# Router choices made by quarters inside the logits block, and list hits laid out with the batch's columns innermost

## The chip, the cores and the metric

The kernel runs on one core of a Trainium2 chip. The metric is device time in microseconds (us) of one launch, the median of several runs. PE is TensorE, DVE is VectorE, ACT is ScalarE, POOL is GpSimd, SP is SyncE, which here issues most DMAs.

## What is computed

One decoder layer on 8192 tokens of width 256: self-attention, cross-attention, and a mixture of experts, each followed by a layer norm. The part that matters here is the router:

```python
cap = int(math.ceil(CF * N / E))            # N = 8192 tokens, E = 8 experts: 1229
probs = jax.nn.softmax(x @ Wr + br, axis=-1)
gates, ids = jax.lax.top_k(probs, K)        # K = 2
rank = jnp.arange(M) - starts[s_ids]
valid = rank < cap                          # each expert keeps its cap largest gates
disp_tok = jnp.zeros((E * cap + 1,), jnp.int32).at[pos].set(s_tok)[:E * cap]
```

The tokens of each list are then gathered, run through that expert's two matrices, scaled by their gate and added back.

## The kernel before

The program is a row of blocks, each with one instruction stream per engine and a barrier at its end: attention_layers, logits_block, route_block, experts_block. A wait on a semaphore holds its engine's stream in order.

**logits_block** (L853) makes the logits of 64 tiles of 128 tokens, in 16 groups of NB = 4 tiles. For group g PE transposes the 4 tiles (L924, lg_T), ACT copies them out of PSUM as the high part (L949), DVE subtracts to make the low part (L968, both in lg_xT), PE multiplies by the router's weights (L903, lg_L), ACT adds the bias (L942), PE transposes back (L913, lg_B), and DVE sums high and low into logits (L958, take). PE's stream is software pipelined: T(g), L(g-1), B(g-2). The product L(g-1) waits for DVE's subtraction of g-1; T(g) waits for that of g-2. SP loads group g once T(g-4) is done.

**route_block** (L976) begins with the choices, on all 64 tiles at once (128x512 elements): largest logit subtracted (L1178, L1179), exp on ACT (L1098), division (L1181 to L1183), the two largest probabilities with their experts (L1188 to L1198), and the kept gates (L1199 to L1201), which SP stores to DRAM. Four operations write the gates by runs (L1205), PE transposes them (L1130), DVE copies them to gt (L1210) and takes their high half (L1212). Each DVE operation is linked to the next by a semaphore. Then 15 steps find each expert's threshold (L1220 to L1235: two counts on DVE, one on ACT, one small matmul). Scans and a transpose give each choice its slot.

The slots are turned into lists by 8 batches of 16 columns, the **hits**. DVE compares: hit_row (L1286, 128x1280) and hit_lane (L1288, 128x2048), both 16-bit. hit_row is multiplied by the token's tag into tagged, by ACT as 16 small activations for six batches (L1119), by DVE for batches 3 and 7 (L1292). PE sums 16 products per batch (L1155). The buffers are a ring of 4. After the last batch DVE makes the ids (L1298 to L1307), POOL gathers the rows (L1339), PE transposes them (L1161), and experts_block follows.

## Time and profile before

| what | us |
|---|---|
| three runs | 1593.59, 1595.56, 1596.47 |
| median | 1595.56 |
| the profiled execution, its own time | 1598.71 |
| its span in the trace | 1597.0 |
| PE, DVE, ACT, POOL busy | 1412.9, 1029.9, 1012.3, 617.8 |

The page cuts the span into 40 slices of 40 us. PE is busy for nine tenths or more of nearly every slice, except from about 910 to 1090 us, where its digits fall to 6, 8, 2, 1, 2, 7 and the granted clock to 9, 8, 6, 5, 5, 8. That is the stretch of logits_block and route_block; the change lies in it.

### The profile page before, as it was taken

To read this page: it belongs to the slowest core of one execution; us is meant where nothing else is said; L and a number is where in the kernel's file an instruction comes from. 1 tells how busy PE (TensorE), PEld (TensorE's weight loads), DVE (VectorE), ACT (ScalarE), POOL (GpSimd) and SP (SyncE) were. 2 spreads that over 40 slices of the span, in tenths; PEclk is the share of its full clock that TensorE was granted. 3 is DMA by queue.
4 is the path that set the end of the run, shared out by engine and by line. 5 is a ranking of instruction groups with operands and counts; after the bars stand their busy time and mean duration, and the time that the engine had idled before them with its cause. 6 is when DMAs were issued, how large, how long until landed. Compare 5 with 4: busy or idle time off the path is not lost. (4 is left out here: it accounts for less than half of the span.)

```text
span 1597.0 us, 43845 instructions
## 1 busy us (share of the span) xinstructions
PE 1412.9 (88%) x17886; PEld 1187.4 (74%) x17886; DVE 1029.9 (64%) x2261; ACT 1012.3 (63%) x1550; POOL 617.8 (39%) x688
## 2 busy tenths in 40 slices
PE   8999999999999999999999682127999999999990
PEld 5777777777777777777777551027999999999980
DVE  5666666666677777777777547894454454454583
ACT  4677777777777777777777453165565565565563
POOL 2644444454542323232222100013455455455486
PEclk9999999999999999999999986558999999999995
DMA  6022222121122222222221363003443443443365
GB/s 193 22 62 62 62 62 61 49 65 51 61 62 68 81 78 76 64 81 81 81 81 42 92 195 70 0 7 103 96 88 60 96 104 49 99 102 51 93 237 184
DMA packets 115144, 130.73 MB, mean 82 GB/s; under 512 B 26651, under 2 KB 97085, under 8 KB 114945
## 3 DMA queue, kind: packets, MB, share of 16 engines
q1 hardware_dynamic: 100288, 106.18, 21.6%
q0 software_dynamic: 14656, 21.74, 7.8%
q8 instruction: 144, 2.36, 0.6%
q14 instruction: 56, 0.45, 0.1%
HBM read 83.73 MB, written 44.16 MB: 80 GB/s over the span
## 5 line engine op out<-in xcount | busy, mean ns | idle before, releaser
L527 ACT ACTIVATE at_pr<-at_A 128x2048 f32<-128x2048 f32 x128 | 240.7, 1881 | 145.7 <-PE at_A L347 145.7
L622 DVE TENSOR_REDUCE at_mx<-at_A 128x12 f32<-128x1536 f32 x128 | 224.7, 1755 | 57.5 <-PE at_A L312 53.8
L767 POOL TENSOR_SCALAR_AFFINE_SELECT at_pr<-at_pr 128x2048 f32<-128x2048 f32 x64 | 128.4, 2007 | 205.3 <-ACT at_pr L527 205.2
L1849 POOL DMA_INDIRECT total<-ex_o,ids x70 | 116.0, 1657 | 190.8 <-DVE ex_o L1777 175.9
L1718 DVE TENSOR_TENSOR ex_hT<-ex_h,ex_hT 128x384 fp32r<-128x384 f32 (+1 forms) x192 | 113.2, 589 | 97.9 <-ACT ex_hT L1651 81.7
L658 DVE TENSOR_TENSOR at_oT<-at_C,at_oT 128x512 fp32r<-128x512 f32 x64 | 44.3, 692 | 165.0 <-ACT at_oT L540 165.0
L347 PE MATMUL at_A<-at_qp,at_kt 32*128 32x256 f32 x2048 | 139.8, 388 | 0.0
L362 PE MATMUL at_C<-at_pr,at_v 128*32 128x128 f32 x4096 | 138.3, 276 | 1.0 <-ACT at_oq L534 1.0
L1650 ACT ACTIVATE ex_h<-ex_U,ex_b 128x384 f32<-128x384 f32 (+1 forms) x192 | 116.6, 607 | 33.1 <-PE ex_U L35 27.9
L362 PEld LDWEIGHTS at_C<-at_pr,at_v 128*32 128x32 f32 x4096 | 104.0, 109 | 43.3 <-issue 42.1
L35 PE MATMUL ex_U<-ex_xT,ex_w_even 128*128 128x384 f32 (+1 forms) x576 | 114.1, 357 | 5.1 <-PEq L992 4.0
L35 PE MATMUL ex_D<-ex_w_even,ex_hT 128*128 128x256 f32 (+1 forms) x960 | 117.3, 281 | 1.1 <-DVE ex_raw L1772 0.9
L35 PEld LDWEIGHTS ex_D<-ex_w_even,ex_hT 128*128 128x128 f32 (+1 forms) x960 | 115.1, 184 | 2.8 <-DVE ex_raw L1772 2.3
L774 POOL TENSOR_SCALAR at_shift<-at_mv 128x2 f32<-128x2 f32 x64 | 14.6, 228 | 264.9 <-DVE at_mv L686 262.4
L35 PE MATMUL ex_D<-ex_w_odd,ex_hT 128*128 128x256 f32 (+1 forms) x960 | 116.6, 281 | 0.3
L1625 ACT CAST ex_xT<-ex_T 128x384 fp32r<-128x384 f32 (+1 forms) x46 | 20.9, 507 | 150.6 <-PE ex_T L1569 150.6
L35 PEld LDWEIGHTS ex_D<-ex_w_odd,ex_hT 128*128 128x128 f32 (+1 forms) x960 | 115.1, 184 | 1.4 <-DVE ex_raw L1772 0.9
L1651 ACT ACTIVATE ex_hT<-ex_U,ex_b 128x384 fp32r<-128x384 f32 (+1 forms) x192 | 115.1, 599 | 0.0
L35 PEld LDWEIGHTS ex_U<-ex_xT,ex_w_even 128*128 128x128 f32 x576 | 105.2, 192 | 10.3 <-issue 4.4
L35 PE MATMUL ex_U<-ex_xT,ex_w_odd 128*128 128x384 f32 (+1 forms) x576 | 110.9, 351 | 0.0
L35 PE MATMUL at_B<-at_wo,at_oT 128*128 128x256 f32 x768 | 107.8, 290 | 1.4 <-DVE at_oT L658 1.4
L35 PE MATMUL at_B<-at_wv,at_sT 128*128 128x256 f32 x768 | 106.7, 288 | 0.0
(245 smaller groups left out, 3069.7 us busy)
## 6 DMA issues: line engine op xcount, KB each, us to landing
ex_w_in<-in_w SPq DMA_DIRECT2D x16, 1024.0 KB
at_turned<-in_x_turned SPq DMA_DIRECT2D x16, 512.0 KB, 4.7
at_x<-in_x SPq DMA_DIRECT2D x16, 512.0 KB, 4.1
x<-at_y SPq DMA_DIRECT2D x32, 256.0 KB, 2.4
at_x<-x SPq DMA_DIRECT2D x16, 512.0 KB, 4.0
at_turned<-in_ctx_turned SPq DMA_DIRECT2D x16, 512.0 KB, 4.7
rows<-at_y SPq DMA_DIRECT2D x32, 256.0 KB, 2.2
total<-at_y SPq DMA_DIRECT2D x32, 256.0 KB, 3.3
```

What stands on the lines that cost most here:

```text
L35: last = nc.tensor.matmul(out, pick_l(left, a), pick_r(right, b), start=(start and n == 0), stop=(stop and n == 2))
L347: last = nc.tensor.matmul(A[:, i, n, :, :], kt[rows, g % 2, half, tok], qp[rows, g % 2, half, :, tok], start=False, stop=(n == 1), skip_gr ...
L362: last = nc.tensor.matmul(b[32 * j:32 * j + VW, (2 * n + quad) * P:(2 * n + quad + 1) * P], v[:, g % 2, 2 * np_ + n, half * HEADS_HALF + 4 ...
L527: nc.scalar.activation(pr[:, k % 2].rearrange("p i n a q -> p (i n a q)"), A[:].rearrange("p i n a q -> p (i n a q)"), ACT.Exp).then_inc(e ...
L622: nc.vector.tensor_reduce(mx[:, k % 2, 0:12], A[:, 0:3].rearrange("p i n a k -> p (i n a) k"), AX, ALU.max).then_inc(max_done, 1)
L658: nc.vector.tensor_tensor(oT[:, u % 2, 1].rearrange("p t n -> p (t n)"), C[1][:, :], oT[:, u % 2, 0].rearrange("p t n -> p (t n)").bitcast ...
L767: nc.gpsimd.affine_select(out=t, in_=t, compare_op=ALU.is_ge, fill=0.0, base=0, pattern=[[0, 16], [1, P]], channel_multiplier=-1).then_inc ...
L1625: nc.scalar.copy(xT[:, par(j, ch), 0, half, :widths[ch]], T[half][:, 0:widths[ch]]).then_inc(x_hi, 1)
L1650: nc.scalar.activation(h[:, m % HR, 0:n], U[m % UP][:, 0:n], ACT.Silu, bias=b1[:, j, m:m + 1])
L1651: nc.scalar.activation(hT[:, par(j, ch), 0, m, 0:n], U[m % UP][:, 0:n], ACT.Silu, bias=b1[:, j, m:m + 1]).then_inc(u_done, 1)
L1718: nc.vector.tensor_tensor(hT[:, par(j, ch), 1, m, 0:n], h[:, m % HR, 0:n], hT[:, par(j, ch), 0, m, 0:n].bitcast(FP32), ALU.subtract).then_ ...
L1849: nc.gpsimd.indirect_dma_start(sum_dram, bass.IndirectOffsetOnAxis(ap=ids[0:n, e, at:at + 1], axis=0), o[0:n, pr, b, :], None, bounds_chec ...
```

## The change

- The choices move from route_block into logits_block, in four quarters of 16 tiles (four groups). Quarters 0 to 2 are worked on inside the loop over groups: DVE does subtract_largest at g = 5, 9, 13, divide and the first choice at g = 6, 10, 14, the second choice and keep_gates at g = 7, 11, 15, always behind that group's subtraction and take. Quarter 3 follows after the last take. ACT does each quarter's exp behind add_bias. PE's transpose of the runs and the copy to gt also move there. first and second become 16-bit.
- SP loads three constants and stores two blocks of zeros first in logits_block, and stores the gates in four pieces at its end. In route_block ACT's conversion of the first expert's weights comes after the steps, and some of POOL's memsets stand behind its first signal.
- hit_row, hit_lane and tagged have the batch's 16 columns innermost, and iota_h is spread to 128x2048 by ACT, so that DVE's operands there are 16-bit with step one. PE and ACT now read one column of the batch at a step of 16 elements (32 bytes).
- ACT makes the tags of batches 0, 2 and 4, DVE those of 1, 3, 5, 6 and 7.
- In experts_block rstd and shift become views of mv.

```diff
+            for dst, name in ((iota8, "iota8"), (same, "same_expert"), (limits, "limits")):
+                sp.dma_start(dst[:], consts[name]).then_inc(zeroed, 16)
+            sp.wait_ge(wr_ready, 1)
+            sp.dma_start(rows_dram[groups * G:groups * G + P, :], zero[:]).then_inc(zeroed, 16)
+            sp.dma_start(sum_dram[groups * G:groups * G + P, :], zero[:, 0:D]).then_inc(zeroed, 16)
             for g in range(LOADS, groups):
                 sp.wait_ge(t_full, g - LOADS + 1)
                 sp.dma_start(x2[:, g % LOADS], rows_dram[g * G:(g + 1) * G, 0:D]
                              .rearrange("(b p) n -> p b n", p=P)).then_inc(x_loaded[g % LOADS], 16)
-            sp.wait_ge(zero_made, 1)
-            sp.dma_start(rows_dram[groups * G:groups * G + P, :], zero[:]).then_inc(zeroed, 16)
-            sp.dma_start(sum_dram[groups * G:groups * G + P, :], zero[:, 0:D]).then_inc(zeroed, 16)
-            sp.wait_ge(zeroed, 32)
+            sp.wait_ge(zeroed, 80)
+            for k in range(tiles // QUARTER):
+                sp.wait_ge(gates_made, k + 1)
+                sp.dma_start(rows_dram[k * QUARTER * P:(k + 1) * QUARTER * P, D:D + E].rearrange("(t p) e -> p t e", p=P),
+                             logits[:, k * QUARTER:(k + 1) * QUARTER, :]).then_inc(gates_stored, 16)
...
+            pe.wait_ge(runs_made, tiles // QUARTER)
+            for j in range(TJ):
+                last = nc.tensor.matmul(tb[0][:, j * P:(j + 1) * P], runs[:, j, :, :].rearrange("p e c -> p (e c)"),
+                                        ident[:], start=True, stop=True, is_transpose=True)
+            last.then_inc(b_full, 1)
...
+            def exponential(k):
+                act.wait_ge(differences, k + 1)
+                nc.scalar.activation(pr[:, k * QUARTER:(k + 1) * QUARTER, :], pr[:, k * QUARTER:(k + 1) * QUARTER, :],
+                                     ACT.Exp).then_inc(exps, 1)
+
             act.wait_ge(const_in, 48)
+            nc.scalar.activation(warm[:], ident[:, 0:1], ACT.Exp)
             for g in range(groups):
                 act.wait_ge(t_full, g + 1)
                 if g >= 2:
@@ -949,7 +987,10 @@
                     nc.scalar.copy(xT[:, g % 2, 0, half, :], tb[2 * (g % 2) + half][:, :]).then_inc(a_copied, 1)
                 if g >= 1:
                     add_bias(g - 1)
+                if g >= NB + 2 and (g - 2) % NB == 0:
+                    exponential((g - 2) // NB - 1)
             add_bias(groups - 1)
+            exponential(tiles // QUARTER - 1)
...
+            def subtract_largest(k):
+                ts = slice(k * QUARTER, (k + 1) * QUARTER)
+                dve.wait_ge(b_done, (k + 1) * NB)
+                link(v.tensor_reduce(col[:, ts], logits[:, ts], AX, ALU.max))
+                v.tensor_tensor(pr[:, ts], logits[:, ts], wide(col[:, ts]), ALU.subtract).then_inc(differences, 1)
+
+            def divide(k):
+                ts = slice(k * QUARTER, (k + 1) * QUARTER)
+                dve.wait_ge(exps, k + 1)
+                link(v.tensor_reduce(col2[:, ts], pr[:, ts], AX, ALU.add))
+                link(v.reciprocal(col[:, ts], col2[:, ts]))
+                link(v.tensor_tensor(pr[:, ts], pr[:, ts], wide(col[:, ts]), ALU.mult))
+                link(v.tensor_reduce(gates[:, 0, ts], pr[:, ts], AX, ALU.max))
+
+            def choose(k, kth):
+                ts = slice(k * QUARTER, (k + 1) * QUARTER)
+                src, chosen = ((pr, first), (gm, second))[kth]
+                link(v.tensor_tensor(eq[:, ts], src[:, ts], wide(gates[:, kth, ts]), ALU.is_equal))
+                link(v.tensor_tensor(cand[:, ts], eq[:, ts], lower, ALU.mult))
+                link(v.tensor_reduce(col[:, ts], cand[:, ts], AX, ALU.min))
+                link(v.tensor_tensor(chosen[:, ts], cand[:, ts], wide(col[:, ts]), ALU.is_equal))
+                if kth == 0:
+                    link(v.scalar_tensor_tensor(gm[:, ts], chosen[:, ts], -2.0, pr[:, ts], ALU.mult, ALU.add))
+                    link(v.tensor_reduce(gates[:, 1, ts], gm[:, ts], AX, ALU.max))
+
+            def keep_gates(k):
+                ts = slice(k * QUARTER, (k + 1) * QUARTER)
+                link(v.tensor_tensor(eq[:, ts], first[:, ts], second[:, ts], ALU.add))
+                v.tensor_tensor(logits[:, ts], pr[:, ts], eq[:, ts], ALU.mult).then_inc(gates_made, 1)
+                dve.wait_ge(gates_made, k + 1)
+                for j in range(TJ):
+                    ins = v.scalar_tensor_tensor(runs[:, j, :, k * QUARTER // TJ:(k + 1) * QUARTER // TJ],
+                                                 eq[:, ts].rearrange("p (c j) e -> p j e c", j=TJ)[:, j], -1.0,
+                                                 logits[:, ts].rearrange("p (c j) e -> p j e c", j=TJ)[:, j], ALU.add, ALU.add)
+                ins.then_inc(runs_made, 1)
...
+                if g == NB:
+                    dve.wait_ge(zeroed, 80)
+                    v.tensor_copy(limits_h[:], limits[:])
+                    v.tensor_copy(same_h[:], same[:])
+                k, step = divmod(g - 1, NB)
+                if k >= 1 and step == 0:
+                    subtract_largest(k - 1)
+                if k >= 1 and step == 1:
+                    divide(k - 1)
+                    choose(k - 1, 0)
+                if k >= 1 and step == 2:
+                    choose(k - 1, 1)
+                    keep_gates(k - 1)
             take(groups - 2)
             take(groups - 1)
-
-
-def route_block(nc, tiles, cap, logits, rows_dram, ids, sh, consts):
+            k = tiles // QUARTER - 1
+            subtract_largest(k)
+            divide(k)
+            choose(k, 0)
+            choose(k, 1)
+            keep_gates(k)
+            dve.wait_ge(b_full, groups + 1)
+            v.tensor_copy(gt[:], tb[0][:])
...
-    DVE_TAGS = 4
+    ACT_TAGS = (0, 2, 4)
+    DVE_TAGS = (1, 3, 5, 6, 7)
     RING = 4
+    EARLY = 4
...
-        iota_h = sb("iota_h", [P, P], FP16)
+        iota_h = sb("iota_h", [P, P, BATCH], FP16)
+        tag_h = sb("tag_h", [P, tiles], FP16)
-        hit_lane = sb("hit_lane", [P, RING, BATCH, P], FP16)
-        hit_row = sb("hit_row", [P, RING, BATCH, ROWS], FP16)
-        tagged = sb("tagged", [P, RING, BATCH, ROWS], FP16)
+        hit_lane = sb("hit_lane", [P, RING, P, BATCH], FP16)
+        hit_row = sb("hit_row", [P, RING, ROWS, BATCH], FP16)
+        tagged = sb("tagged", [P, RING, ROWS, BATCH], FP16)
...
-            nc.scalar.activation(warm[:, 0:1], logits[:, 0, 0:1], ACT.Exp)
-            act.wait_ge(routed, 1)
-            nc.scalar.activation(pr[:, :, :], pr[:, :, :], ACT.Exp).then_inc(act_done, 1)
-            act.wait_ge(const_in, 160)
-            nc.scalar.activation(warm[:, 1:2], dummy[:], ACT.Sign)
-            act.wait_ge(sh["w_in"], 32)
-            for src, dst, _ in weights:
-                nc.scalar.copy(dst[:, 0], src[:]).then_inc(sh["w_hi"], 1)
-            act.wait_ge(split, 1)
+            nc.scalar.activation(warm[:, 0:1], gt[:, 0:1], ACT.Sign)
             nc.scalar.activation(low[:], gt[:].bitcast(U16).rearrange("p (f a) -> p f a", a=2)[:, :, 0], ACT.Copy,
                                  scale=1.0 / (1 << LOW_BITS)).then_inc(low_made, 1)
+            act.wait_ge(cleared, 1)
...
+            act.wait_ge(const_in, 128)
+            nc.scalar.copy(tag_h[:], tag[:])
+            nc.scalar.copy(iota_h[:], iota_row[:].unsqueeze(2).to_broadcast([P, P, BATCH])).then_inc(spread, 1)
+            act.wait_ge(sh["w_in"], 32)
+            for src, dst, _ in weights:
+                nc.scalar.copy(dst[:, 0], src[:]).then_inc(sh["w_hi"], 1)
             for b in range(Q // BATCH):
                 part, kth = divmod(b, 2)
-                if b % DVE_TAGS == DVE_TAGS - 1:
+                if b not in ACT_TAGS:
                     continue
                 act.wait_ge(rows_hit, b + 1)
                 for k in range(BATCH):
                     t = part * BATCH + k
-                    ins = nc.scalar.activation(tagged[:, b % RING, k, :], hit_row[:, b % RING, k, :], ACT.Copy, scale=tag[:, t:t + 1])
+                    ins = nc.scalar.activation(tagged[:, b % RING, :, k], hit_row[:, b % RING, :, k], ACT.Copy, scale=tag[:, t:t + 1])
...
-                pe.wait_ge(tags_made, b + 1 - (b + 1) // DVE_TAGS)
-                if b % DVE_TAGS == DVE_TAGS - 1:
-                    pe.wait_ge(dve_tags, (b + 1) // DVE_TAGS)
+                if b in ACT_TAGS:
+                    pe.wait_ge(tags_made, ACT_TAGS.index(b) + 1)
+                else:
+                    pe.wait_ge(dve_tags, DVE_TAGS.index(b) + 1)
                 for k in range(BATCH):
-                    last = nc.tensor.matmul(bi[:, part, :], hit_lane[:, b % RING, k, :], tagged[:, b % RING, k, :],
+                    last = nc.tensor.matmul(bi[:, part, :], hit_lane[:, b % RING, :, k], tagged[:, b % RING, :, k],
...
+            v.tensor_copy(high[:], gt[:].bitcast(I16).rearrange("p (f a) -> p f a", a=2)[:, :, 1]).then_inc(tried, 1)
...
             dve.wait_ge(cleared, 1)
...
-            v.tensor_copy(iota_h[:], iota_row[:])
             link(v.tensor_scalar(places[:, 1, :], slots[:], P.bit_length() - 1, None, ALU.logical_shift_right))
             v.tensor_copy(lane_h[:], places[:, 0, :])
             link(v.tensor_copy(row_h[:], places[:, 1, :]))
+            dve.wait_ge(spread, 1)
             for b in range(Q // BATCH):
                 part, kth = divmod(b, 2)
                 qs = slice(kth * tiles + part * BATCH, kth * tiles + (part + 1) * BATCH)
                 at = b % RING
                 if b >= RING:
                     dve.wait_ge(batch_done, b - RING + 1)
-                v.tensor_tensor(hit_row[:, at], row_h[:, qs].unsqueeze(2).to_broadcast([P, BATCH, ROWS]),
-                                iota_h[:, 0:ROWS].unsqueeze(1).to_broadcast([P, BATCH, ROWS]), ALU.is_equal).then_inc(rows_hit, 1)
-                v.tensor_tensor(hit_lane[:, at], lane_h[:, qs].unsqueeze(2).to_broadcast([P, BATCH, P]),
-                                iota_h[:].unsqueeze(1).to_broadcast([P, BATCH, P]), ALU.is_equal).then_inc(lanes_hit, 1)
-                if b % DVE_TAGS == DVE_TAGS - 1:
+                v.tensor_tensor(hit_row[:, at], row_h[:, qs].unsqueeze(1).to_broadcast([P, ROWS, BATCH]),
+                                iota_h[:, 0:ROWS, :], ALU.is_equal).then_inc(rows_hit, 1)
+                v.tensor_tensor(hit_lane[:, at], lane_h[:, qs].unsqueeze(1).to_broadcast([P, P, BATCH]),
+                                iota_h[:], ALU.is_equal).then_inc(lanes_hit, 1)
+                if b in DVE_TAGS:
                     dve.wait_ge(rows_hit, b + 1)
                     v.tensor_tensor(tagged[:, at], hit_row[:, at],
-                                    tag[:, part * BATCH:(part + 1) * BATCH].unsqueeze(2).to_broadcast([P, BATCH, ROWS]),
+                                    tag_h[:, part * BATCH:(part + 1) * BATCH].unsqueeze(1).to_broadcast([P, ROWS, BATCH]),
                                     ALU.mult).then_inc(dve_tags, 1)
...
-            for i in range(STEPS):
-                for j in range(3):
-                    nc.gpsimd.memset(third[:, i, j:j + 1], (j + 1) * step_of(i) - half_unit(i))
             for j in range(3):
                 nc.gpsimd.memset(tries[:, j:j + 1], (j + 1) * step_of(0) - half_unit(0))
+            for steps in (range(1, EARLY), range(EARLY, STEPS)):
+                for i in steps:
+                    for j in range(3):
+                        ins = nc.gpsimd.memset(third[:, i, j:j + 1], (j + 1) * step_of(i) - half_unit(i))
+                ins.then_inc(cleared, 1)
             nc.gpsimd.memset(ones[:], 1.0)
             nc.gpsimd.memset(xg[:, :, parts[-1] - 1, :], 0.0).then_inc(cleared, 1)
-            pool.wait_ge(cleared, 1)
-            pool.wait_ge(gates_stored, 16)
+            pool.wait_ge(cleared, 3)
+            pool.wait_ge(gates_stored, 64)
...
-        rstd = sb("rstd", [P, tiles + LT])
-        shift = sb("shift", [P, tiles + LT])
+        rstd = mv[:, :, 1]
+        shift = mv[:, :, 0]
```

Left out: declarations, the lines that the moved ones replace (L1178 to L1210 of before), and the handing over of the tiles.

On VectorE, the start of the logits loop stood so before (lg_xT is the subtraction, logits the take; from there on two of the one and one of the other alternate):

```order
L962 CAST lg_wr_s<-lg_wr 128x2x8
L964 TENSOR_TENSOR lg_wr_s<-lg_wr,lg_wr_s 128x2x8
L968 TENSOR_TENSOR lg_xT<-lg_T,lg_xT 128x512 x6
L958 TENSOR_REDUCE logits<-lg_B 128x32
L968 TENSOR_TENSOR lg_xT<-lg_T,lg_xT 128x512 x2
```

Now, from the round of group 5 to that of group 6 (lg_probs, lg_eq, lg_cand and lg_gm are the choices' tiles):

```order
L1058 TENSOR_TENSOR lg_xT<-lg_T,lg_xT 128x512 x2
L999 TENSOR_REDUCE logits<-lg_B 128x32
L1018 TENSOR_REDUCE lg_col<-logits 128x16
L1019 TENSOR_TENSOR lg_probs<-logits,lg_col 128x128
L1058 TENSOR_TENSOR lg_xT<-lg_T,lg_xT 128x512 x2
L999 TENSOR_REDUCE logits<-lg_B 128x32
L1024 TENSOR_REDUCE lg_col<-lg_probs 128x16
L1025 RECIPROCAL lg_col<-lg_col 128x16
L1026 TENSOR_TENSOR lg_probs<-lg_probs,lg_col 128x128
L1027 TENSOR_REDUCE lg_gates<-lg_probs 128x16
L1032 TENSOR_TENSOR lg_eq<-lg_probs,lg_gates 128x128
L1033 TENSOR_TENSOR lg_cand<-lg_eq,lg_iota 128x128
```

Two operations have come behind the take of group 5's round, ten behind group 6's (six shown). The round of group 7:

```order
L1058 TENSOR_TENSOR lg_xT<-lg_T,lg_xT 128x512 x2
L999 TENSOR_REDUCE logits<-lg_B 128x32
L1032 TENSOR_TENSOR lg_eq<-lg_gm,lg_gates 128x128
L1033 TENSOR_TENSOR lg_cand<-lg_eq,lg_iota 128x128
L1034 TENSOR_REDUCE lg_col<-lg_cand 128x16
L1035 TENSOR_TENSOR second<-lg_cand,lg_col 128x128
L1042 TENSOR_TENSOR lg_eq<-first,second 128x128
L1043 TENSOR_TENSOR logits<-lg_probs,lg_eq 128x128
L1046 SCALAR_TENSOR_TENSOR lg_runs<-lg_eq,logits 128x8x4 x4
```

Ten more operations stand there; two more quarters repeat the same.

On VectorE, over the hits, batches 0 to 3 before:

```order
L1286 TENSOR_TENSOR rt_hit_row<-rt_row_h,rt_iota_h 128x1280
L1288 TENSOR_TENSOR rt_hit_lane<-rt_lane_h,rt_iota_h 128x2048
L1286 TENSOR_TENSOR rt_hit_row<-rt_row_h,rt_iota_h 128x1280
L1288 TENSOR_TENSOR rt_hit_lane<-rt_lane_h,rt_iota_h 128x2048
L1286 TENSOR_TENSOR rt_hit_row<-rt_row_h,rt_iota_h 128x1280
L1288 TENSOR_TENSOR rt_hit_lane<-rt_lane_h,rt_iota_h 128x2048
L1286 TENSOR_TENSOR rt_hit_row<-rt_row_h,rt_iota_h 128x1280
L1288 TENSOR_TENSOR rt_hit_lane<-rt_lane_h,rt_iota_h 128x2048
L1292 TENSOR_TENSOR rt_tagged<-rt_hit_row,rt_tag 128x1280
```

and now:

```order
L1355 TENSOR_TENSOR rt_hit_row<-rt_row_h,rt_iota_h 128x1280
L1357 TENSOR_TENSOR rt_hit_lane<-rt_lane_h,rt_iota_h 128x2048
L1355 TENSOR_TENSOR rt_hit_row<-rt_row_h,rt_iota_h 128x1280
L1357 TENSOR_TENSOR rt_hit_lane<-rt_lane_h,rt_iota_h 128x2048
L1361 TENSOR_TENSOR rt_tagged<-rt_hit_row,rt_tag_h 128x1280
L1355 TENSOR_TENSOR rt_hit_row<-rt_row_h,rt_iota_h 128x1280
L1357 TENSOR_TENSOR rt_hit_lane<-rt_lane_h,rt_iota_h 128x2048
L1355 TENSOR_TENSOR rt_hit_row<-rt_row_h,rt_iota_h 128x1280
L1357 TENSOR_TENSOR rt_hit_lane<-rt_lane_h,rt_iota_h 128x2048
L1361 TENSOR_TENSOR rt_tagged<-rt_hit_row,rt_tag_h 128x1280
```

The shapes are the same; DVE has a tagged operation behind batch 1 too, five over all in place of two.

## Rows read from the trace of the kernel before

**Rows 1.** Busy time by stretch: us, PE, PEld, DVE, ACT, POOL, then granted clock, DMA share, GB/s.

```profile
930.00:960.00 30.00, 30.00 (x210) 19.85 (x208) 17.86 (x38) 21.35 (x40) 0.00 (x0) 1.00 0.74 202
...
1037.00:1070.30 33.30, 9.78 (x128) 8.54 (x128) 31.91 (x20) 24.36 (x96) 0.00 (x0) 0.50 0.00 1
```
**Rows 2.** Timeline of TensorE, one round of the logits loop: start, length, what.

```profile
941.74 1.09 PE L924 MATMUL lg_T<-lg_ident,lg_x 128*128 128x128 f32 x8
942.59 1.17 PE L903 MATMUL lg_L<-lg_xT,lg_wr_s 128*16 128x512 f32 x4
943.69 0.41 PE L913 MATMUL lg_B<-lg_ident,lg_lT 16*128 16x16 f32 x4
944.03 1.09 PE L924 MATMUL lg_T<-lg_ident,lg_x 128*128 128x128 f32 x8
```
**Rows 3.** The same round on VectorE.

```profile
943.49 1.29 DVE L968 TENSOR_TENSOR lg_xT<-lg_T,lg_xT 128x512 fp32r<-128x512 f32 x2 [0.88 <-ACT lg_xT L949]
944.70 0.21 DVE L958 TENSOR_REDUCE logits<-lg_B 128x32 f32<-128x64 f32 x1
```
**Rows 4.** Timeline of VectorE from the last logits to the first count.

```profile
965.55 0.23 DVE L958 TENSOR_REDUCE logits<-lg_B 128x32 f32<-128x64 f32 x1 [0.62 <-PE lg_B L913]
966.10 0.69 DVE L1178 TENSOR_REDUCE rt_col<-logits 128x64 f32<-128x512 f32 x1 [0.32 <-PEq L858]
966.82 0.69 DVE L1179 TENSOR_TENSOR rt_probs<-logits,rt_col 128x512 f32<-128x512 f32 x1
968.20 0.69 DVE L1181 TENSOR_REDUCE rt_col<-rt_probs 128x64 f32<-128x512 f32 x1 [0.70 <-ACT rt_probs L1098]
...
982.08 1.31 DVE L1205 SCALAR_TENSOR_TENSOR rt_runs<-rt_eq,rt_cand 128x128 f32<-128x128 f32 x4
984.66 0.69 DVE L1210 COPY rt_gt<-rt_T 128x512 f32<-128x512 f32 x1 [1.27 <-PE rt_T L1130]
...
985.85 0.75 DVE L1220 TENSOR_SCALAR_CACHE_REDUCE rt_marks<-rt_high,rt_tries 128x512 f32<-128x512 f32 x1
```
**Rows 5.** VectorE's groups by shape, whole run: count, busy, mean ns.

```profile
L648 DVE RECIPROCAL at_rden<-at_C 128x16 f32<-128x16 f32 x128 | 32.1, 251 | 3.8 <-issue 2.3 <-PE at_C L377 1.4
...
L1205 DVE SCALAR_TENSOR_TENSOR rt_runs<-rt_eq,rt_cand 128x128 f32<-128x128 f32 x4 | 1.3, 382 | 0.0
...
L1201 DVE COPY rt_gate_rows<-rt_cand 128x512 f32<-128x512 f32 x1 | 0.4, 427 | 0.0
...
L1302 DVE TENSOR_TENSOR rt_shifts<-rt_found,rt_part_base 128x280 f32<-128x280 f32 x1 | 0.4, 440 | 0.0
...
L1302 DVE TENSOR_TENSOR rt_shifts<-rt_found,rt_part_base 128x40 f32<-128x40 f32 x1 | 0.2, 190 | 0.0
```
**Rows 6.** Timeline of GpSimd, start of the routing block.

```profile
966.20 1.55 POOL L1328 MEMSET rt_third<- 128x1 f32 x45
```
**Rows 7.** Granted clock and busy time before the logits block (columns as in 1).

```profile
908.00:912.00 4.00, 1.69 (x13) 1.21 (x12) 2.26 (x7) 0.26 (x1) 1.29 (x4) 1.00 0.46 127
912.00:916.00 4.00, 2.89 (x12) 2.64 (x12) 0.69 (x1) 1.32 (x3) 0.06 (x1) 0.63 1.01 320
```
**Rows 8.** Timeline of VectorE over the hits.

```profile
1037.22 1.49 DVE L1286 TENSOR_TENSOR rt_hit_row<-rt_row_h,rt_iota_h 128x1280 f16<-128x1280 f16 x1
1038.63 2.28 DVE L1288 TENSOR_TENSOR rt_hit_lane<-rt_lane_h,rt_iota_h 128x2048 f16<-128x2048 f16 x1
...
1051.64 1.49 DVE L1292 TENSOR_TENSOR rt_tagged<-rt_hit_row,rt_tag 128x1280 f16<-128x1280 f16 x1
...
1070.36 0.20 DVE L1298 COPY rt_id_parts<-rt_I 128x40 f32<-128x40 f32 x1 [1.41 <-PE rt_I L1155]
```
**Rows 9.** Timeline of ScalarE and of TensorE over the hits.

```profile
1038.75 12.18 ACT L1119 ACTIVATE rt_tagged<-rt_hit_row,rt_tag 128x80 f16<-128x80 f16 x48 [19.53 <-DVE rt_hit_row L1286]
...
1069.10 1.22 PE L1155 MATMUL rt_I<-rt_tagged,rt_hit_lane 128*128 128x80 f16 x16 [0.98 <-DVE rt_tagged L1292]
```
**Rows 10.** TensorE's groups by shape, whole run: bf16 scores at two steps.

```profile
L341 PE MATMUL at_A<-at_mT,at_sel 32*128 32x128 bf16 x2048 | 51.6, 216 | 6.4 <-issue 3.8 <-DVE at_mx L622 2.6
L312 PE MATMUL at_A<-at_kt,at_qp 32*128 32x128 bf16 x2048 | 51.5, 215 | 0.9 <-ACT at_pr L527 0.9
```

145 lines of the change are left out of this document (68 added, 77 removed).

## The prediction

> **What bounds the kernel now.** I read the page's slices first: PE is the bound nearly everywhere, except around logits_block and route_block, where the change lies. The table of stretches [rows 1] splits that part in two. In the loop over groups PE is busy for all of 30 us at full clock, while DVE works 17.9 us of it. Over the hits it is turned about: DVE is busy 31.9 of 33.3 us, PE 9.8, the clock is at its lower level, and POOL and the DMA queues do nothing. The timelines then show what a saving is worth in each.
>
> The loop: PE's operations of one round follow each other without a gap and the next round begins 944.03 - 941.74 = 2.29 us later [rows 2]. On DVE a round has 0.88 us of waiting, for ACT's copy of PE's transpose [rows 3]. That idle time is not freely usable. The subtraction of the group ends at 943.49 + 1.29 = 944.78, and the product that reads it comes as soon as PE has done the next transposes (issued from 944.03 in 0.85 us, as the 942.59 behind 941.74 shows), at 944.88. The slack is 0.1 us.
>
> The tail: from the end of the last take (965.78) to the first count (985.85) are 20.07 us in which DVE's linked operations follow each other, with short waits for exp, constants and the transpose [rows 4]. Nothing else works there that anything waits for. The hits: each DVE operation starts 0.08 us before the end of the one in front [rows 8], so DVE sets the pace until the last batch, after which PE's 16 products give 1.41 us of idle time.
>
> **Sum, part by part.** Durations are from one profiled execution of 1598.71 us (span 1597.0), 3.15 above the median of 1595.56. I take the differences from the profile and put them on the median.
>
> *The hits.* Rows of 1280 and 2048 elements take 1.49 and 2.28 us [rows 8]: 1.03 ns per element and 0.17 us fixed. The changed operands are all 16-bit at step one; before, one of them repeats a value. The trace has no two-source operation of that form. The bounds are the same rate as now, and half the time per element, which the SBUF copy of 512 shows (427 ns, against 0.69 us for the subtraction of 512) [rows 4, 5]. I take half: the row of the copy is nearest in that its operands are at step one in SBUF, and the rows of the hits fail just that. This gives 0.17 + 0.66 = 0.83 and 0.17 + 1.05 = 1.22 us, or 0.75 + 1.14 = 1.89 from start to start. Eight batches and five tags (0.75) are 18.9 us; with the 0.08 and the 1.41 behind them 20.4, against 1070.36 - 1037.22 = 33.14 before. Gain 12.8.
> The Trainium skill, "VectorE: DVE Perf Modes", section on the perf-mode tier table, has 16-bit tensor_tensor in SBUF at two elements per cycle; by its 1224 ns for 2048 elements the sum is the same, and no row of before shows it.
>
> Can ACT and PE follow? ACT's tags take 12.18 / 48 = 0.254 us each, 4.1 a batch [rows 9]. Batch 0's are done 4.9 us after the start; batch 4's row hits are ready at about 9.8, so its tags end at 13.9, when PE has caught up. PE then has batches 4 to 7 at 1.22 us each, against DVE's last tag at 18.9. PE is not the bound unless its batch grows beyond (18.9 - 13.9) / 3 = 1.7 us. It now reads both operands at a step of 32 bytes. Lower bound of that price: none, as bf16 scores read at step two (L312; the kernel reads the upper half of 32-bit words) take 215 ns against 216 at step one (L341) [rows 10]. Upper bound: what strided reading costs DVE, 382 ns for 128 elements at L1205 [rows 5] against the 280 worked out below, 0.8 ns more per element. I take none, since the row is TensorE's own, and keep the other end as a rival.
>
> *The tail.* Now only a quarter is behind the last take. An operation on 128 elements: between 0.44 us for 280 and 0.69 for 512 [rows 4, 5] the slope is 1.08 ns, so 0.28; linked ones start 966.82 - 966.79 = 0.03 later, 0.31 each. The quarter has 18, one of them a reciprocal of 16 (0.25 + 0.03): 5.55. The exp gap is 0.70 for the whole and I take 0.4. The four run operations cost 1.31 whole; on 32 elements each I take 0.6 (0.3 to 1.3). Then as before the transpose (1.27), gt (0.69) and the barrier (0.32) [rows 4]. At the new block's start the cast takes 0.46, but POOL's first signal now gates the count: 12 of its small memsets at 1.55 / 45 = 0.034 us [rows 6] and the first memset, some 0.75 in all. Sum 6.55 + 1.27 + 0.69 + 0.32 + 0.75 = 9.6, against 20.07. Gain 10.5. The wait for constants disappears, since they land during the loop.
>
> *The loop.* DVE gets behind the take: 2 operations at g = 5, 9, 13 (0.6 us), 10 at 6, 10, 14 (3.1), 6 linked ones and the runs at 7, 11, 15 (1.9 + 0.6 = 2.5). The first fits into 0.88. The second holds the next group's subtraction back by 3.1 - 0.88 = 2.2, and PE, queued in order behind the product that waits for it, by 2.1. At the third the copy is long there, so DVE runs without waiting: another 2.5 - 0.88 = 1.6. PE loses 3.7 us a quarter, and can't catch up since it has no slack of its own. Two quarters lose 7.4; the last loses 2.1 and then some 0.5, as the extra work of g = 15 lies partly beside PE's last products. Together 10.0, nearly all that the tail gives. ACT's exp (some 0.3) lies in its own idle time, before DVE is through with the take. SP's constants and zeros come ahead of the group loads, which have three rounds of lead; the gates go after all loads.
>
> *Small ones.* The cast of iota leaves DVE: 0.1. ACT's spreading and the weights' conversion lie beside the scans and slots, 16 us long. The stores of gates are waited for 80 us later. rstd and shift change addresses only: 0.
>
> Sum: + 10.0 - 10.5 - 12.8 - 0.1 = -13.4. On the profiled execution this is 1585.3, on the median **1582.2 us**. What is late next is still DVE in both stretches.
>
> **Rivals.**
> *A, strided reading costs PE and ACT.* At 0.8 ns more per element PE's batch is 1.22 + 16 x 80 x 0.0008 = 2.25 us and ACT's 5.1. ACT ends batch 4's tags at 0.8 + 3 x 5.1 = 16.1, PE ends four batches later, at 25.1, against 20.4: 4.7 back, 1587. Against it stands the step-two row; for it, that step two stays within a few bytes. Chance 0.18.
> The Trainium skill, "SBUF — State Buffer", section Door 1, says that full rate needs at least two consecutive accesses in each 16-byte line; at 32 bytes none has that. It speaks for A, and the step-two row does not refute it, since four such elements share a line.
>
> *B, the clock falls in the loop.* Before the block the clock fell within 912 to 916 after 4 us with PE busy for 1.69 [rows 7]. The changed loop has two rounds with PE busy 2.3 of some 4.4 and 3.9 us. If it falls there, the two rounds behind run at the lower level and take up to double, 2.3 us more each: for three quarters between 3 and 11, I take 8: 1590. Against it: the rounds are busier than that stretch. Chance 0.15.
>
> *C, slower: the compares keep their rate.* If DVE takes 16-bit pairs at one element per cycle although the step is one, the hits are 8 x 3.61 + 5 x 1.41 + 1.49 = 37.4 us, 4.3 more than before, as three more tags have come to DVE. With the rest, -0.6, the kernel is at 1599.3. It decides from the point where the hit operations keep over 0.9 of their present time. For it: no row of this form exists. Against it: the copy's row. Chance 0.10.
>
> *D, the loop hides the choices.* If PE made up what it loses, 3 or 4 us less: 1578. Its rows have no gap to do that. It lies within the forecast's own bounds.
>
> **How the numbers follow.** The forecast has 0.48 and its own range is 1578 to 1586 (loop 8 to 13, runs 0.3 to 1.3). A 0.18, B 0.15, C 0.10, and 0.09 for combinations and what I have not seen. From 1577 to 1592 the range takes in the forecast, A and most of B, and leaves out C and the rest. A measurement of this kernel can tell about 0.2% (3.2 us) from no change: under 1592.4 is faster. Faster 0.82, the same 0.07, slower 0.11.
>
> **What would show it.** In the profile after: hit_lane at 1.2 us and hit_row at 0.8 (C: 2.3 and 1.5); DVE without idle time over the hits and 20 us for them (A: PE without idle from batch 4 on, and products further apart than 76 ns); the loop 10 us longer, with waits of PE's product for DVE's subtraction of about 2 us, twice a quarter, and granted clock 1.00 (B: 0.5 in places); 9 to 10 us from last take to first count. The forecast is wrong if the loop isn't lengthened or is by over 14, or if the hits take over 24.

## The result

The changed kernel took 1592.27 us in the median of 20 runs (1589.25 to 1595.11), the kernel before 1595.3 us in as many (1592.98 to 1596.93). The ratio is 0.9979, with a 95% interval of 0.9973 to 0.9985: faster by 3.0 us, of a forecast of 13.4. The direction came out, and the time lies 0.3 us outside the range, which ended at 1592.

The two profiled executions (1590.64 against 1598.71 us, spans 1588.9 and 1597.0) stand 5.0 us further apart than the medians do. That is more than the effect itself, so no sum can be closed on two profiles alone; ten more, of the experiments, are used below.

**The hits.** VectorE's timeline of the changed kernel, the first batches, the end of the last, and the id copy (to be laid beside [rows 8]):

```profile
1036.51 0.83 DVE L1355 TENSOR_TENSOR rt_hit_row<-rt_row_h,rt_iota_h 128x1280 f16<-128x1280 f16 x1
1037.25 1.22 DVE L1357 TENSOR_TENSOR rt_hit_lane<-rt_lane_h,rt_iota_h 128x2048 f16<-128x2048 f16 x1
...
1045.97 0.83 DVE L1355 TENSOR_TENSOR rt_hit_row<-rt_row_h,rt_iota_h 128x1280 f16<-128x1280 f16 x1 [0.42 <-PE rt_I L1251]
...
1056.24 0.82 DVE L1361 TENSOR_TENSOR rt_tagged<-rt_hit_row,rt_tag_h 128x1280 f16<-128x1280 f16 x1
1064.86 0.20 DVE L1367 COPY rt_id_parts<-rt_I 128x40 f32<-128x40 f32 x1 [7.79 <-PE rt_I L1251]
```

ScalarE's whole part of the same stretch, and TensorE's (to be laid beside [rows 9]):

```profile
1037.37 17.34 ACT L1219 ACTIVATE rt_tagged<-rt_hit_row,rt_tag 128x80 f16<-128x80 f16 x48 [13.26 <-DVE rt_hit_row L1355]
```

```profile
1043.31 5.07 PE L1251 MATMUL rt_I<-rt_tagged,rt_hit_lane 128*128 128x80 f16 x32 [12.03 <-ACT rt_tagged L1219]
1049.09 5.08 PE L1251 MATMUL rt_I<-rt_tagged,rt_hit_lane 128*128 128x80 f16 x32 [0.71 <-ACT rt_tagged L1219]
1054.85 9.97 PE L1251 MATMUL rt_I<-rt_tagged,rt_hit_lane 128*128 128x80 f16 x64 [0.68 <-ACT rt_tagged L1219]
```

VectorE's 0.83, 1.22 and 0.82 us are what was forecast. But it is through at 1057.06 (1056.24 + 0.82), and then waits 7.79 us for TensorE's last products. ScalarE's row has no gap: 48 tags at 17.34 / 48 = 0.361 us, 5.8 us a batch instead of 4.1. TensorE's rows have 32 products in 5.07 us, 0.158 us each, 2.5 us a batch instead of 1.22. From first row hits to id copy are 28.35 us. Before they were 33.14, and 20.4 were forecast: a gain of 4.8, not 12.8.

**The loop.** The rows of TensorE's timeline between 930 and 973 that have a wait in front of them; before there is no such row between 930 and 960:

```profile
946.48 1.09 PE L930 MATMUL lg_L<-lg_xT,lg_wr_s 128*16 128x512 f32 x4 [1.98 <-ACT lg_xT L987]
...
950.29 1.09 PE L930 MATMUL lg_L<-lg_xT,lg_wr_s 128*16 128x512 f32 x4 [1.36 <-ACT lg_xT L987]
...
959.32 1.84 PE L930 MATMUL lg_L<-lg_xT,lg_wr_s 128*16 128x512 f32 x4 [1.99 <-ACT lg_xT L987]
...
972.16 1.14 PE L930 MATMUL lg_L<-lg_xT,lg_wr_s 128*16 128x512 f32 x4 [3.02 <-issue]
```

The waits are put down to ScalarE's copy, which had long been made; what came late is VectorE's subtraction. Counted from the start of the transposes in front (943.41 and 947.85), where the product used to follow after 0.85 us, the first two products are late by 2.2 and 1.6 us: the 2.1 and 1.6 of the forecast. The second quarter has only one wait (third row), since the work behind it ran slower and took up the time of the second; the last has one of 3.02 us, of which 0.78 stood there before too. The third row reads 1.84 us where the others read 1.09 to 1.14. Table of stretches, columns as in [rows 1]:

```profile
954.00:958.00 4.00, 3.33 (x25) 2.32 (x24) 3.66 (x14) 2.89 (x7) 0.00 (x0) 1.00 0.80 222
958.00:962.00 4.00, 2.68 (x10) 1.28 (x11) 3.79 (x14) 1.12 (x2) 0.00 (x0) 0.67 0.42 59
```

The granted clock fell to its lower level for part of the time behind the third wait. Here that cost nothing: from that product to the third transposes after it are 966.77 - 959.32 = 7.45 us, and the same work behind the first wait, at full clock, took 953.94 - 946.48 = 7.46. The last take ends at 974.93 (974.55 + 0.38), before at 965.78.

**The tail.** VectorE, from the last takes to the first count, beside [rows 4]:

```profile
974.55 0.38 DVE L999 TENSOR_REDUCE logits<-lg_B 128x32 f32<-128x64 f32 x2
...
982.92 0.69 DVE L1084 COPY gates_turned<-lg_T 128x512 f32<-128x512 f32 x1 [1.21 <-PE lg_T L964]
983.91 0.45 DVE L1274 CAST rt_high<-gates_turned 128x512 f32<-128x512 int16 x1 [0.30 <-PEq L864]
984.66 0.75 DVE L1285 TENSOR_SCALAR_CACHE_REDUCE rt_marks<-rt_high,rt_tries 128x512 f32<-128x512 f32 x1 [0.31 <-POOL rt_third L1400]
```

984.66 - 974.93 = 9.73 us, against 20.07 before and 9.6 in the forecast. From the first count to the first row hits are 51.85 us (51.37 before).

### The profile page after: what moved, and what is told of

It reads as the page before. It is cut to its first block and busy times, and to the rows that moved or that the text cites. A ratio compares the mean times of both kernels' runs of the same rounds, so it can differ in the third digit from the quotient of the medians.

```text
span 1588.9 us, 43874 instructions
## 1 busy us (share of the span) xinstructions
PE 1427.2 (90%) x17886; PEld 1199.7 (76%) x17886; DVE 1026.2 (65%) x2328; ACT 1008.9 (63%) x1507; POOL 619.0 (39%) x685
```

## The experiments

Ten kernels ran. Ratios are to the kernel before, run on the same chip.

**Undo one part, do one part.** e1_old_hits is the changed kernel with the old hits, e1_new_hits_only the kernel before with the new ones; these are the main lines of the second's edit (undone in the first):

```diff
-    DVE_TAGS = 4
+    ACT_TAGS = (0, 2, 4)
+    DVE_TAGS = (1, 3, 5, 6, 7)
-        iota_h = sb("iota_h", [P, P], FP16)
+        iota_h = sb("iota_h", [P, P, BATCH], FP16)
-        hit_lane = sb("hit_lane", [P, RING, BATCH, P], FP16)
+        hit_lane = sb("hit_lane", [P, RING, P, BATCH], FP16)
...
-        tagged = sb("tagged", [P, RING, BATCH, ROWS], FP16)
+        tagged = sb("tagged", [P, RING, ROWS, BATCH], FP16)
```

> The changed kernel with its hits as before: columns not innermost, 32-bit tags, ACT six batches of tags and DVE two; the choices stay by quarters. Theory 1 (the hits gained 4.8 us, the choices by quarters gave what the loop took: -10.3 + 9.2 + 0.5 = -0.6): hits from first to id copy 33.1 us, kernel about 4.8 us over the changed one, so 0.999 to 1.001 of the kernel before. Theory 2 (the hits gained nothing in a typical run, and the 3 us are the quarters' or the experts' block's): the same as the changed kernel, 0.998. Theory 3 (the choices by quarters lose in a typical run, 2 us or more, and the hits gain more than 5): 1.002 or above.

Measured: 1595.39 us, ratio 1.0004 (0.9995 to 1.0013). The hits last 1072.44 - 1039.30 = 33.14 us.

> The kernel before with the new hits alone (columns innermost, 16-bit operands, ACT's tags for batches 0, 2, 4); the choices stay behind the loop. Theory 1: hits 28.4 us long instead of 33.1, kernel 4.8 us shorter than before, ratio 0.997; if the quarters are worth -0.6 it stands within 1 us of the changed kernel. Theory 2 (hits gain nothing in a typical run): 1.000. Theory 3 (quarters lose 2 us or more): under 0.996, faster than the changed kernel.

Measured: 1590.38 us, ratio 0.9971 (0.9961 to 0.9982). The hits last 1064.85 - 1036.53 = 28.32 us. The 4.8 us of the hits show in full, which refutes theory 2, and both intervals exclude the numbers of theory 3. By the interval of e1_old_hits the quarters alone are worth between a gain of 0.8 us and a loss of 2.1: nothing, or a small loss. The ratio of e1_new_hits_only lies 1.3 us below that of the changed kernel, where theory 1 had at most 1; that too speaks for a small loss.

**Tags on VectorE alone.**

```diff
-    ACT_TAGS = (0, 2, 4)
-    DVE_TAGS = (1, 3, 5, 6, 7)
+    ACT_TAGS = ()
+    DVE_TAGS = tuple(range(8))
```

> The changed kernel with all eight batches of tags on DVE, none on ACT. Theory 1 (ACT's 48 tags at 0.361 us set when PE can begin batch 4, then PE's four batches at 2.5 us): ACT's chain goes; DVE needs 8 x 1.89 + 8 x 0.75 = 21.1 us, PE keeps up at 2.5 us a batch against DVE's 2.64, and the id copy comes 21.1 + 2.5 = 23.7 us after the first hit row: 4.6 us less than the changed kernel's 28.35, about 1587.6. Rival (PE's products are slow because they collide with DVE's accesses, not for their own step): with DVE busy all the time they stay at 0.155 us or grow, and PE becomes the bound at over 2.7 us a batch, 25 us or more.

Measured: 1586.75 us, ratio 0.9946 (0.9932 to 0.9959). The id copy comes 1060.09 - 1036.34 = 23.75 us after the first row hits, and TensorE's row is

```profile
1039.18 20.87 PE L1251 MATMUL rt_I<-rt_tagged,rt_hit_lane 128*128 128x80 f16 x128 [8.08 <-DVE rt_tagged L1361]
```

VectorE is busy without a gap here, and TensorE's 20.87 / 128 = 0.163 us a product is just VectorE's pace of 2.61 us a batch; products slowed by VectorE's accesses would have shown as more. The changed kernel's own rows say the same: VectorE is through at 1057.06 and ScalarE at 1054.71, and TensorE's last 64 products, from 1054.85 on, still took 0.156 us each. The hits are 4.6 us shorter and the kernel 5.5: ScalarE's chain of slow tags had held TensorE back.

**What is the price of the step?** e1_probe adds groups of 16 products ahead of the hits and groups of 8 tags in ScalarE's idle time, each on a line of its own:

```diff
+            for _ in range(16):
+                nc.tensor.matmul(bn[0][:, 0:ROWS], flat[:, 0:P], flat[:, 0:ROWS], start=True, stop=True)
+            for _ in range(16):
+                nc.tensor.matmul(bn[0][:, 0:ROWS], iota_h[:, :, 0], flat[:, 0:ROWS], start=True, stop=True)
+            for _ in range(16):
+                nc.tensor.matmul(bn[0][:, 0:ROWS], flat[:, 0:P], iota_h[:, 0:ROWS, 0], start=True, stop=True)
...
```

> Measures by itself; the output is unchanged. On PE, ahead of the hits, eight groups of 16 products 128x128 by 128x80, 16-bit, each on a line of its own: both operands at step one; weights at 32 bytes; moving at 32 bytes; both; both at 4, at 8, at 16 bytes; both at step one again. On ACT, in its idle time, four groups of 8 tags of 80 elements: source and output at step one; source at 32 bytes; output at 32 bytes; both. Theory 1 (the step costs): step one 0.064 to 0.076 us a product, both at 32 bytes 0.155 us, and one of the two operands alone carries most of it; ACT both 0.36 us and both at step one 0.25. Rival (PE slow from colliding with DVE): both at 32 bytes under 0.1 us, since nothing else reads there, and in ACT's idle time all four groups near 0.25. A threshold rule (two accesses in 16 bytes) expects 4 and 8 bytes as cheap as step one and 16 bytes as dear as 32.

TensorE's timeline; the lines are, in order, step one, weights at 32 bytes, moving operand at 32, both at 32, both at 4, at 8, at 16, step one again:

```profile
1030.58 1.27 PE L1259 MATMUL rt_N<-rt_iota_h 128*128 128x80 f16 x16
1031.65 1.27 PE L1261 MATMUL rt_N<-rt_iota_h 128*128 128x80 f16 x16
1032.72 2.53 PE L1263 MATMUL rt_N<-rt_iota_h 128*128 128x80 f16 x16
1035.07 2.66 PE L1265 MATMUL rt_N<-rt_iota_h 128*128 128x80 f16 x16
1037.54 1.25 PE L1267 MATMUL rt_N<-rt_iota_h 128*128 128x80 f16 x16
1038.59 1.40 PE L1269 MATMUL rt_N<-rt_iota_h 128*128 128x80 f16 x16
1039.81 2.59 PE L1271 MATMUL rt_N<-rt_iota_h 128*128 128x80 f16 x16
1042.22 0.76 PE L1273 MATMUL rt_N<-rt_iota_h 128*128 128x80 f16 x16
```

The pace is the distance of the starts over 16: 0.067 us at step one; 0.067 with the weights at 32 bytes; 0.147 with the moving operand there; 0.154 with both; 0.066 at 4 bytes, 0.076 at 8, 0.151 at 16. VectorE was busy beside dear and cheap groups alike. The dear groups are those whose moving operand is at 16 or 32 bytes. Stretches of two of them, columns as in [rows 1]:

```profile
1034.00:1036.00 2.00, 2.00 (x15) 1.76 (x14) 1.86 (x7) 0.00 (x0) 0.00 (x0) 1.00 0.00 0
...
1040.00:1042.00 2.00, 2.00 (x15) 1.93 (x14) 2.00 (x3) 2.00 (x8) 0.00 (x0) 1.00 0.00 0
```

Here the clock was at its higher level (2.4 GHz), and a product still took 0.15 us, as in the hits at the lower one (0.158, granted 0.50). So the price isn't paid in TensorE's clock.

The cheap groups need a second look, because their pace does hang on the clock. The granted clock was 0.50 or 0.51 during the first group at step one, the one with the weights at 32 bytes, and those at 4 and 8 bytes. It was 1.00 in the last group, where the same sixteen products at step one took 0.76 us in place of 1.27. The last batch of e2_step8 (below) has both operands at 8 bytes and ran at a granted clock of 1.00 (1056.3 to 1057.7):

```profile
1056.34 1.37 PE L1253 MATMUL rt_I<-rt_tagged,rt_hit_lane 128*128 128x80 f16 x16 [0.77 <-DVE rt_tagged L1363]
```

So 8 bytes are nearly free at the lower clock (1.40 us here for sixteen products, against 1.27), where the hits ran; at the higher one they took 1.37 us against 0.76. Weights at 32 bytes alone, and 4 bytes, were measured at the lower clock only.
The Trainium skill, "SBUF — State Buffer", section Door 1, asks for at least two consecutive accesses in each 16-byte line for full bandwidth: a step of 8 bytes has two, a step of 16 has one. The groups agree with that at the lower clock; at the higher one 8 bytes already cost, with both operands there. The same passage counts 8 bf16 elements, which are 16 bytes, as a free step, and by the 0.151 us measured here they are not. The weights, at 0.067 us either way, show no price at the lower clock.

ScalarE's, in order: step one, source at 32 bytes, output at 32, both:

```profile
1023.53 2.12 ACT L1217 ACTIVATE rt_flat_out<-rt_iota_h,rt_tag 128x80 f16<-128x80 f16 x8
1025.56 2.72 ACT L1219 ACTIVATE rt_flat_out<-rt_iota_h,rt_tag 128x80 f16<-128x80 f16 x8
1028.18 3.02 ACT L1221 ACTIVATE rt_scratch<-rt_iota_h,rt_tag 128x80 f16<-128x80 f16 x8
1030.72 3.20 ACT L1223 ACTIVATE rt_scratch<-rt_iota_h,rt_tag 128x80 f16<-128x80 f16 x8
```

By the starts, 0.254, 0.328 and 0.318 us a tag, and with both at most 3.20 / 8 = 0.40. Each side has its price on ScalarE.

**Runs of four columns.**

```diff
-        hit_lane = sb("hit_lane", [P, RING, P, BATCH], FP16)
+        hit_lane = sb("hit_lane", [P, RING, SETS, P, COLS], FP16)
...
-                                iota_h[:], ALU.is_equal).then_inc(lanes_hit, 1)
+                                iota_h[:].unsqueeze(1).to_broadcast([P, SETS, P, COLS]), ALU.is_equal).then_inc(lanes_hit, 1)
```

with COLS = 4 and SETS = 4, and hit_row, tagged and iota_h alike; TensorE and ScalarE then step by 8 bytes.

> The changed kernel with columns innermost in runs of four instead of sixteen, so that PE and ACT read and write at a step of 8 bytes. Theory 1 (PE pays for the step of its moving operand: 0.147 us a product at 32 bytes, 0.151 at 16, 0.076 at 8 in the measurement by itself): PE's batch is 1.22 us; DVE keeps 0.82 and 1.22 us an operation, and the hits last 20.4 us if ACT's tags are back at 0.25 us, 22.5 if they stay at 0.33 (0.8 + 3 x 5.2 for batch 4's, then four batches of PE at 1.22): 6 to 8 us less than the changed kernel, about 1585. Rival (DVE's rate hangs on a long innermost run): 1.49 and 2.28 us for the hit operations again, 35 us of hits, 1599.

Measured: 1583.62 us, ratio 0.9923 (0.9909 to 0.9937). TensorE's and ScalarE's rows:

```profile
1042.77 2.60 PE L1253 MATMUL rt_I<-rt_tagged,rt_hit_lane 128*128 128x80 f16 x32 [10.54 <-ACT rt_tagged L1221]
```

```profile
1038.32 4.30 ACT L1221 ACTIVATE rt_tagged<-rt_hit_row,rt_tag 128x80 f16<-128x80 f16 x16 [14.53 <-DVE rt_hit_row L1357]
1042.80 8.81 ACT L1221 ACTIVATE rt_tagged<-rt_hit_row,rt_tag 128x80 f16<-128x80 f16 x32 [0.17 <-DVE rt_hit_row L1357]
```

0.081 us a product and 8.81 / 32 = 0.275 us a tag, VectorE's operations at 0.82 and 1.22 as before, and the hits last 1057.75 - 1037.46 = 20.29 us. That is the forecast's 20.4: with the step's price nearly gone, the rest of the sum held.

**The tagged rows by column.** Only the moving operand goes back to step one:

```diff
-        tagged = sb("tagged", [P, RING, ROWS, BATCH], FP16)
+        tagged = sb("tagged", [P, RING, BATCH, ROWS], FP16)
...
-                    v.tensor_tensor(tagged[:, at], hit_row[:, at],
+                    v.tensor_tensor(tagged[:, at].rearrange("p k r -> p r k"), hit_row[:, at],
```

> The changed kernel with the tagged rows alone kept by column, so that PE's moving operand is at step one while its weights (hit_lane) stay at 32 bytes. Theory 1 (only the moving operand's step costs): products at 0.067 us, 1.07 a batch. ACT writes at step one and reads at 32 bytes, 0.33 us a tag; DVE's five tag operations write at 160 bytes, 0.75 us each if the output's step costs nothing, 1.41 if it takes the half rate away. Hits 8 x 1.89 + 5 x 0.75 to 1.41 + 1.15 = 20.1 to 23.3 us, 5 to 8 us less than the changed kernel. Rival (weights' step costs as well, hidden in the measurement by itself by its order): products over 0.1 us, over 1.7 us a batch.

Measured: 1604.64 us, ratio 1.0055 (1.0040 to 1.0070). TensorE does as theory 1 has it, with the weights still at 32 bytes (16 products in 1.26 us, against 1.22 in [rows 9]); VectorE does not:

```profile
1053.66 1.26 PE L1251 MATMUL rt_I<-rt_tagged,rt_hit_lane 128*128 128x80 f16 x16 [4.78 <-ACT rt_tagged L1219]
```

```profile
1051.04 5.60 DVE L1361 TENSOR_TENSOR rt_tagged<-rt_hit_row,rt_tag_h 128x1280 f16<-128x1280 f16 x1
1056.22 1.07 DVE L1355 TENSOR_TENSOR rt_hit_row<-rt_row_h,rt_iota_h 128x1280 f16<-128x1280 f16 x1
```

1056.22 - 1051.04 = 5.18 us for 1280 elements, 4.0 ns each, against 0.75 us in the changed kernel and at most 1.41 expected. Five such operations make the hits 43.4 us long. The rival on weights falls, at the lower clock at which the hits run, and my bound for a 16-bit output written at 160 bytes was far too low.

**Two operations a round.** The loop's choices are cut to what a round can hide:

```diff
                 if k >= 1 and step == 1:
-                    divide(k - 1)
-                    choose(k - 1, 0)
+                    dve.wait_ge(exps, k)
+                    total_of(ts)
                 if k >= 1 and step == 2:
-                    choose(k - 1, 1)
-                    keep_gates(k - 1)
+                    divide(ts)
+                if k >= 1 and step == 3:
+                    mark(ts, 0)
```

total_of is the sum and the reciprocal, divide the product and the largest, mark the comparison with the largest and its product with iota8; all else follows at full width behind the loop.

> The changed kernel with only two operations of the choices in each round of the loop (largest, subtraction; sum, reciprocal; product, largest; two of the first choice), and the rest behind the loop at full width. Theory 1 (a round hides 0.88 us of DVE's work, and what is over that is lost on PE): two linked operations of 0.31 us fit, so the loop is as long as before the change, 9 us shorter than the changed one; the part from the last take to the first count grows from 9.7 to about 14.6 us (8 x 0.31 + 0.4 for the last quarter, 2 of 0.45, 8 x 0.72 and 2.0 for gates and runs, 3.0 behind). Net 4 us less than the changed kernel, 1588. Rival (waits of the loop come from the semaphores that DVE's linked operations put ahead of the subtraction, or from the loads, not from work over 0.88 us): the loop stays some 3 us or more longer than before the change, and the kernel is no faster than the changed one.

Measured: 1584.88 us, ratio 0.9936 (0.9922 to 0.9950). The tail is 978.50 - 963.11 = 15.4 us, 5.7 more than in the changed kernel, and the kernel still gained some 7 us on it, where 4 were expected. So its loop must have become 12 to 13 us shorter, and the changed kernel's loop is, in a typical run, longer than its profile shows. From the third group's transposes to the end of the last take, in every profile:

```
kernel               third transposes  last take's end  us
before                         930.33           965.78  35.45
e1_new_hits_only               929.80           965.23  35.43
e2_partial                     927.59           963.11  35.52
e2_both                        929.94           965.41  35.47
changed                        929.71           974.93  45.22
e1_probe                       927.84           975.08  47.24
e1_dve_tags                    928.14           975.40  47.26
e2_step8                       928.87           976.53  47.66
e1_old_hits                    930.65           978.37  47.72
e2_tagged_by_column            929.50           977.22  47.72
```

The six kernels with the changed loop have the same instructions in it. They lost 9.8 us in the profile of the changed kernel, 11.8 to 12.3 in the five others, 11.7 in the mean. In e1_old_hits the same stretches read

```profile
942.00:946.00 4.00, 3.46 (x27) 2.42 (x25) 3.69 (x13) 2.88 (x7) 0.00 (x0) 1.00 0.86 245
946.00:950.00 4.00, 2.55 (x10) 1.30 (x11) 3.76 (x15) 1.25 (x3) 0.00 (x0) 0.72 0.50 147
950.00:954.00 4.00, 4.00 (x26) 2.88 (x25) 3.14 (x8) 1.89 (x4) 0.00 (x0) 0.86 0.35 84
...
962.00:966.00 4.00, 3.67 (x14) 1.89 (x13) 3.35 (x10) 1.17 (x4) 0.00 (x0) 0.50 0.25 20
966.00:970.00 4.00, 4.00 (x24) 3.13 (x25) 1.79 (x5) 2.26 (x5) 0.00 (x0) 0.72 0.00 0
```

The clock fell twice behind a wait of 2 us, and after the second it stayed down while TensorE was the bound again (busy 4.00 of 4.00 us at 966). TensorE's rows of e1_old_hits show what that cost:

```profile
960.28 1.08 PE L930 MATMUL lg_L<-lg_xT,lg_wr_s 128*16 128x512 f32 x4 [1.98 <-ACT lg_xT L987]
...
966.40 1.96 PE L951 MATMUL lg_T<-lg_ident,lg_x 128*128 128x128 f32 x8
...
969.57 1.09 PE L951 MATMUL lg_T<-lg_ident,lg_x 128*128 128x128 f32 x8
...
974.92 1.80 PE L930 MATMUL lg_L<-lg_xT,lg_wr_s 128*16 128x512 f32 x4 [3.00 <-issue]
```

From the product behind the wait to the third transposes after it are 969.57 - 960.28 = 9.29 us, where the changed kernel's profile has 7.45 for the same work: 1.84 lost. From the last product behind a wait to the end of the last take are 978.37 - 974.92 = 3.45 us, against 974.93 - 972.16 = 2.77: 0.68 lost. Together that is the whole of 47.72 - 45.22 = 2.50. The first fall cost nothing (954.91 - 947.45 = 7.46).

**Keep TensorE busy in its waits.**

```diff
                 pe.wait_ge(a_copied, 2 * g + 2)
-                pe.wait_ge(d_copied, 2 * g + 2)
                 if g >= 2:
                     pe.wait_ge(l_done, g - 1)
+                for _ in range({3: 6, 0: 4}.get(g % NB, 0) if g > NB + 2 else 0):
+                    nc.tensor.matmul(lb[g % 2][:, :], wr_s[:, 0, :, :].rearrange("p a e -> p (a e)"),
+                                     xT[:, g % 2, 0, 0, :], start=True, stop=True)
+                pe.wait_ge(d_copied, 2 * g + 2)
```

> The changed kernel with products that nothing needs in PE's waits of the loop: ahead of the wait for DVE's subtraction of groups 7, 11 and 15 six 16x512 products of 0.27 us, of groups 8 and 12 four (their output is overwritten). Theory 1 (rival B of the prediction holds in part: in the profiles of the changed kernel and of five others with its loop, PE's waits of 2 us are followed by stretches at granted clock 0.50, and loop and start take 50.2 to 53.4 us where 40.4 to 41.0 stand without the choices; without a fall it would be some 50): the clock stays at 1.00 in the loop until PE's last work, the loop is 49 to 50.5 us, and the kernel 1.5 to 3 us faster than the changed one, 1589 to 1591. Rival (the lower clock costs nothing since DVE is the bound there anyway, or the fall comes all the same): the loop stays at 51 to 53 us, the time at 1592.

The added products have no use; they only keep TensorE at work while it waits for VectorE. Measured: 1589.35 us, ratio 0.9962 (0.9948 to 0.9976), 2.9 us less than the changed kernel. Two of its stretches:

```profile
958.00:962.00 4.00, 3.47 (x22) 1.83 (x20) 3.79 (x14) 1.36 (x3) 0.00 (x0) 1.00 0.41 54
962.00:966.00 4.00, 3.58 (x22) 1.91 (x21) 3.17 (x8) 1.94 (x4) 0.00 (x0) 1.00 0.24 16
```

The clock reads 1.00 in each stretch from 938 to 974, and from the third transposes (929.77) to the last take's end (974.90) are 45.13 us. Theory 1's loop (by its measure, from the first transposes at 924.82 on, 50.08 us) and time both came. Neither settles it alone: the interval of the time touches that of the changed kernel, whose own profile also had a loop of 45.2 us. With the rows of e1_old_hits, which put all of its 2.5 us where the clock was down and TensorE the bound, the fall of the clock is what parts 45.2 from the 47.2 to 47.7 of the others.

**Both mends together.**

> Both mends together: runs of four columns, two choice operations a round, and ACT's tags for batches 0, 2, 4 and 6. Theory 1: the gains add, about 4 for the loop and 7 to 9 for the hits: 1579 to 1581. DVE's part of the hits is 8 x 1.89 + 4 x 0.75 = 18.1 us. Rival (ACT's four batches of tags at 0.33 us end at 0.8 + 4 x 5.2 = 21.6, and PE's last batch after them): no better in the hits than e2_step8, 22.8 us.

Measured: 1578.49 us, ratio 0.9892 (0.9877 to 0.9907). The hits last 1053.40 - 1032.01 = 21.39 us. ScalarE's row, with the tags of batches 2, 4 and 6:

```profile
1037.35 13.30 ACT L1231 ACTIVATE rt_tagged<-rt_hit_row,rt_tag 128x80 f16<-128x80 f16 x48 [0.16 <-DVE rt_hit_row L1367]
```

It ends at 1050.65, and TensorE's last two batches come behind it: the rival's mechanism, 1.4 us sooner than it said, since a tag took 0.277 us and not 0.33.

> Two operations a round in the loop and runs of four columns, as in e2_both, with ACT's tags for batches 0, 2 and 4 only. Theory (in e2_both ACT's four batches of tags at 0.28 us a tag set the end: its hits took 21.4 us, those of e2_step8 20.3): hits 20.3 us, 1.1 us less than e2_both, 1577.4. Rival (ACT's end there is not what sets it): 21.4 us and 1578.5 again.

Measured: 1578.58 us, ratio 0.9891 (0.9876 to 0.9906). The hits are the expected 1054.02 - 1033.74 = 20.28 us, and the loop 967.13 - 931.64 = 35.49; but the time is that of e2_both, where 1.1 us less was expected. Intervals of 2.4 us to either side can't tell the two apart, and in the profiles the 1.1 us gained in the hits stand against a start of the third transposes that is 1.7 us later (931.64 against 929.94), behind work that the edit doesn't touch. Both are faster than before by 16 to 17 us and than the changed kernel by 14.

## Why the prediction was wrong

*The hits, the step that failed* is the price of the step, put at nothing for TensorE. "It now reads both operands at a step of 32 bytes. ... I take none, since the row is TensorE's own": the row taken [rows 10] has a step of 4 bytes. At the clock of the hits there is little or no price up to 8 bytes, and from 16 on a product takes 0.15 us, in the hits 0.158. So TensorE's batch grew to 2.5 us, past the 1.7 us that the prediction itself named as the point where TensorE becomes the bound. The other end of the bounds, VectorE's 0.8 ns per element [rows 5], gave 2.25 us a batch, near the 2.5 measured. The rule for choosing between far ends ("nearest") was applied to the engine where it should have been applied to the step. The sum also left ScalarE's tag at its 0.254 us [rows 9], although it too would read and write at 32 bytes: measured 0.361. These two are 28.35 - 20.4 = 8.0 us of the 10.4 that are missing, and with 8-byte steps they go (20.29 us in e2_step8).
Rival A was this mechanism, with a chance of 0.18, and its size was too small: it had 25.1 us, from 2.25 and 5.1 us a batch. With 2.5 and 5.8 its own chain gives 0.8 + 17.3 + 4 x 2.5 = 28.1.

*VectorE's rate* was right: 0.82 and 1.22 us against 0.83 and 1.22. Rival C falls.

*The tail* was right: 9.73 against 9.6. Behind it this profile has 0.5 us more than before (51.85 against 51.37), in the first step of the search: from the first count to the first test of the totals are 2.49 us (984.66 to 987.15), 1.86 before. But the five other kernels of the table with the changed loop have 51.2 to 51.3 us there, so that is no term of the change.

*The loop* was right in its mechanism and, at full clock, in its size: 9.8 us in the profile and 9.7 with TensorE kept busy, against 10.0. Rival B was held to be an alternative (0.15); it came on top. In five of six profiles the clock fell so that TensorE's later rounds paid for it, 2 to 2.5 us more, and that makes the loop's term 11.7 in the mean, instead of 10.0. Its price was less than the 8 us I took: a fall costs nothing while VectorE's ten operations set the pace anyway, as behind the first wait of e1_old_hits.

*Rival D* falls: the loop doesn't hide ten operations in a round. It hides two (e2_partial), as [rows 3] say.

With the measured terms: loop + 11.7, tail - 10.3, hits - 4.8 make - 3.4 us; the medians are 3.0 apart, and the interval of the ratio takes in 2.4 to 4.3. The sum leaves next to nothing for other blocks. Of the 5 us by which the two profiled executions stand further apart than the medians, 1.9 are the loop's. Another 2.2 lie in the experts' block, in which the change only makes rstd and shift views: from VectorE's first ex_hT to its first ex_w_odd are 21.56 us before (1090.43 to 1111.99) and 19.35 after (1084.91 to 1104.26). The other ten profiles, with old and new blocks alike, have 18.3 to 19.7 us there, so it is the execution of before that stands out; what made it longer stays open.

## What to carry to other kernels

An operand that is laid out for one engine is read by another: price the step in bytes for each reader, and take the bound from a row with that step, on whatever engine. A run of four 16-bit elements innermost kept VectorE's rate, and TensorE's too at the lower clock; where TensorE runs at the higher one, such a step cost it (1.37 us for sixteen products against 0.76). Work moved beside a busy engine is free up to the idle time of one round (two operations of 0.31 us here) and costs its full excess beyond, plus the clock if the busy engine is left waiting; two profiles don't show that last part, since it differs from one profile to the next.

## What the hardware showed

- At the lower clock a product with a 16-bit moving operand of 80 columns took TensorE 0.067 us at a step of 2 bytes, 0.066 at 4, 0.076 at 8 and 0.158 at 32; weights at 32 bytes added nothing.
- At the higher clock sixteen such products took 0.76 us at step one, 1.37 with both operands at 8 bytes and 2.59 at 16. A higher clock repairs neither of the two.
- ScalarE paid for a 32-byte step on each side: 0.254 us for 80 elements, 0.32 to 0.33 with one side, 0.36 with both in the hits.
- VectorE, writing 16-bit results at 160 bytes, took 4.0 ns per element where contiguous ones took 0.6.
- Where the clock was down while TensorE was the bound, the logits loop grew by 2.5 us in e1_old_hits; where VectorE was, it didn't grow. Products whose results are thrown away kept the granted clock at 1.00 in one profile, with a loop of 45.1 us (47.1 in the mean without them), and the kernel's median was 2.9 us lower.
